# Embedding bags and MLP: indices of two tables first, the other ten inside later halves, compares in pieces

**Trace summary.** One profiled execution on the slowest core, in us unless ns is written; L12 is line 12 of the kernel. 1 busy time (PEld: TensorE's weight loads), 2 busy tenths in 40 slices (PEclk: granted clock), 3 DMA queues, 4 the chain that ended last, 5 costly groups with the idle time before them and its releaser, 6 DMA issues.

```text
span 582.2 us, 16762 instructions
## 1 busy us (share of the span) xinstructions
PE 542.2 (93%) x6892; PEld 416.1 (71%) x6892; DVE 446.8 (77%) x430; ACT 416.2 (71%) x524; POOL 436.3 (75%) x331
## 2 busy tenths in 40 slices
PE   0429999999999999999999999999999999999998
PEld 0317788777778777777887887777787787777543
DVE  4896689689889699699699799798897898870300
ACT  3876788788788688789689698796887878860002
POOL 7787887888888788788788788888888887876000
PEclk9978999999999999999999999999999999999999
DMA  7231423423334233333323324234233333317000
GB/s 206 55 111 25 147 53 87 142 68 110 102 86 139 64 102 112 88 81 111 88 81 111 87 81 117 77 88 142 54 103 120 84 116 86 109 31 171 0 0 0
DMA packets 26364, 52.89 MB, mean 91 GB/s; under 512 B 8163, under 2 KB 9443, under 8 KB 26340
## 3 DMA queue, kind: packets, MB, share of 16 engines
q1 hardware_dynamic: 16100, 42.07, 23.2%
q0 software_dynamic: 10240, 10.51, 9.4%
HBM read 52.55 MB, written 0.00 MB: 90 GB/s over the span
## 4 chain that ended last, share of the span: by engine, by line
PE 57%; DVE 27%; issue 7%; ACT 7%; DMA 1%; SPq 0%; DVEq 0%
PE ps_sum L718 29%; PE ps_sum L728 15%; DVE rest L378 7%; PE ps_count L686 6%; DVE onehot_h L389 6%; DVE counts L413 5%; PE ps_count L789 5%; ACT onehot_h L545 5%; DVE onehot_q L389 5%; DVE lo L383 1%; ACT hi_mid L555 1%; PE ps_sum L817 1%; DMA idx_y<-in_r_idx 1%; ACT counts L563 1%; DVE bag_rows L463 1%
## 5 line engine op out<-in xcount | busy, mean ns | idle before, releaser
L306 POOL DMA_INDIRECT rows<-in_L_rec_emb,idx_rows x320 | 434.6, 1358 | 98.7 <-issue 97.2
L718 PE MATMUL ps_sum<-counts,hi_mid 128*128 128x258 fp8e3 x2352 | 298.5, 282 | 0.1
L718 PEld LDWEIGHTS ps_sum<-counts,hi_mid 128*128 128x128 bf16 x2352 | 221.3, 97 | 69.4 <-issue 20.9
L563 ACT ACTIVATE counts<-ps_count 128x490 int32<-128x490 f32 (+1 forms) x288 | 165.2, 687 | 53.2 <-PE ps_count L686 41.0
L728 PE MATMUL ps_sum<-counts,lo 128*64 128x258 fp8e3 x2352 | 157.6, 282 | 0.0
L728 PEld LDWEIGHTS ps_sum<-counts,lo 128*64 128x64 bf16 x2352 | 124.6, 109 | 17.3 <-issue 6.2
L413 DVE CAST counts<-ps_count 128x490 int32<-128x490 f32 x144 | 86.7, 647 | 59.9 <-PE ps_count L686 47.7
L545 ACT ACTIVATE onehot_h<-onehot_h,worth 128x4312 bf16<-128x4312 bf16 x23 | 89.5, 3889 | 28.5 <-DVE onehot_h L389 28.5
L383 DVE TENSOR_TENSOR lo<-rest 128x896 bf16<-128x896 f32 x84 | 91.7, 1092 | 2.9
L378 DVE TENSOR_TENSOR rest<-values 128x896 f32<-128x896 f32 x84 | 91.1, 1084 | 0.7
L555 ACT ACTIVATE hi_mid<-rest 128x896 bf16<-128x896 bf16 x84 | 80.4, 957 | 14.0 <-DVE rest L378 14.0
(11 more groups left out here) (43 smaller groups left out, 54.8 us busy)
## 6 DMA issues: line engine op xcount, KB each, us to landing
values<-in_L_rec_emb SPq DMA_DIRECT2D x84, 448.0 KB, 3.9
rows<-in_L_rec_emb,idx_rows POOLq DMA_INDIRECT x320
counts<-in_L_rec_W SPq DMA_DIRECT2D x2, 768.0 KB, 8.8
idx_y<-in_r_idx SPq DMA_DIRECT2D x2, 360.0 KB, 5.2
w<-in_L_rec_W SPq DMA_DIRECT2D x1, 512.0 KB
counts<-in_L_rec_W SPq DMA_DIRECT2D x1, 512.0 KB, 11.5
idx_in<-in_r_idx SPq DMA_DIRECT2D x1, 160.0 KB, 2.5
bias<-in_L_rec_b SPq DMA_DIRECT2D x1, 2.0 KB
```

The costliest lines, as they stand in the source:

```text
L306: nc.gpsimd.indirect_dma_start(rows[:, g % SLOTS, j, :], None, emb_rows, bass.IndirectOffsetOnAxis(ap=idx_rows[:, t - TG0, n, j:j + 1].bit ...
L563: last = nc.scalar.activation(counts[hb][:, :, 2 * s * BS + g:2 * (s * BS + n) - 1 + g:2], count_bank(t, hb, s)[g][:, 0:n * CH].rearrange( ...
L718: nc.tensor.matmul(ps_sum[hb][:, 0:BH], hi_mid[:, k, c, :, :].rearrange("p a d -> p (a d)"), count_bytes[hb][:, k * PC + c, 0:F, :], start ...
```

**Starting point.**

- median of 3 runs (lowest, highest): 583.92 us (583.36, 585.29)
- profiled execution: time, span: 583.99 us, 582.2 us
- granted TensorE clock, mean: 0.988
- PE busy: 542.2 us, 93%
- DVE (VectorE) busy: 446.8 us, 77%
- ACT (ScalarE) busy: 416.2 us, 71%
- POOL (GpSimd) busy: 436.3 us, 75%
- chain that ended last: PE 57%, DVE 27%, issue 7%, ACT 7%
- gathers (L306): 320, mean 1358 ns, idle before them 98.7 us, of it 97.2 issue

**Computes.**

```python
pooled = jax.vmap(lambda w, i: w[i].mean(axis=1), in_axes=(0, 1), out_axes=1)(emb, idx)
cat = pooled.reshape(B, -1)                 # 512 x 1024
h = jax.nn.relu(cat @ W0 + b0)              # 1024 -> 512
h = jax.nn.relu(h @ W1 + b1)                # 512 -> 256
out = h @ W2 + b2                           # 256 -> 1
return out[:, 0]
```

**Change tried.** The indices of tables 0 and 1 are loaded first, ahead of the gathered tables' indices, and the other ten behind them. Parts 1 and 2 of the indices are spread within halves 1 and 3, turned by TensorE within halves 2 and 4 (into ps_sum[1], which is free there) and made into q and h behind that. `idx_low` and `spread` move out of counts[1]; half 0's counts use three banks instead of two; `split(0, 0)` stands behind its first three keeps. The one-hots of h are compared in 3 pieces and those of q in 4. The gathered slots are summed at other halves (`slot_sums_in`), and the first halves of the loops are written out.

```diff
+    H_PIECES, Q_PIECES = (0, 8, 15, 22), (0, 6, 11, 17, 22)
...
-        return [g for g in range(NG) if min(-(-(66 * g + 22) // 41), NH) == u]
+        return [g for g in range(NG) if min(-(-(3 * g + 1) // 2), NH) == u]
...
-        def count_bank(t, hb, s):
-            return ps_count[s % 2 if isinstance(t, int) and t == 0 and hb == 0 else s % BANKS]
+        def count_bank(s):
+            return ps_count[s % BANKS]
...
-        INDEX_PARTS = ((0, 2, ps_sum[1]), (2, 7, ps_count[2][0]), (7, TD, ps_count[2][1]))
+        INDEX_PARTS = ((0, 2), (2, 7), (7, TD))
...
+            load_indices(0, INDEX_PARTS[0][1] * J, idx_landed)
             sp.dma_start(idx_in[:], bags[:, TG0 * J:T * J].rearrange("(n p) c -> p n c", p=P)).then_inc(gather_idx_landed, 16)
-            for h in range(2):
-                sp.dma_start(idx_y[64 * h:64 * h + 64, :, :],
-                             bags[h * (B - SHARED):h * (B - SHARED) + SHARED, 0:TD * J].rearrange("(y r) c -> y r c", r=R6)
-                             ).then_inc(idx_landed, 16)
+            load_indices(INDEX_PARTS[0][1] * J, TD * J, late_idx_landed)
...
             def one_hots(t, hb):
                 dve.wait_ge(counted, (2 * t + hb) * STEPS)
-                compare(onehot_h, index_h, CH, t, hb, 0, YP // 2).then_inc(onehot_h_made, 1)
-                compare(onehot_q, index_q, P, t, hb, 0, YP // 2).then_inc(onehot_q_made, 1)
+                for i, (t0, _) in enumerate(INDEX_PARTS):
+                    if t == t0 and hb == 0:
+                        dve.wait_ge(index_h_made, i + 1)
+                        dve.wait_ge(index_q_made, i + 1)
+                for y0, y1 in zip(H_PIECES, H_PIECES[1:]):
+                    last = compare(onehot_h, index_h, CH, t, hb, y0, y1)
+                last.then_inc(onehot_h_made, 1)
+                for y0, y1 in zip(Q_PIECES, Q_PIECES[1:]):
+                    last = compare(onehot_q, index_q, P, t, hb, y0, y1)
+                last.then_inc(onehot_q_made, 1)
...
             # VectorE, before the loop over halves
-            for i in (1, 2):
-                spread_indices(i)
+            for s in range(BANKS):
+                keep(0, 0, s)
             split(0, 0)
-            for s in range(STEPS):
+            for s in range(BANKS, STEPS):
                 keep(0, 0, s)
             one_hots(0, 1)
             for k in range(1, EARLY):
                 split(0, k)
-            find_qh(1)
-            find_qh(2)
-            dve.wait_ge(index_h_made, 3)
-            dve.wait_ge(index_q_made, 3)
...
                 keep_burst(2)
+                if (t, hb) == (0, 1):
+                    dve.wait_ge(late_idx_landed, 32)
+                if (t, hb) in ((0, 1), (1, 1)):
+                    spread_indices(t + 1)
+                if (t, hb) in ((1, 0), (2, 0)):
+                    find_qh(t)
                 if comparing:
                     one_hots((u + 2) // 2, (u + 2) % 2)
...
             # TensorE, within a half
                 for k in (1, 2, 3):
                     sum_lo(k)
+                if part is not None:
+                    turn_indices(part)
                 sum_hi_mid(4)
...
-            turn_indices(1)
-            turn_indices(2)
-            with pe.Fori(0, TD - 2) as t:
-                half(t, 0, (t, 1))
+            half(0, 0, (0, 1))
+            for t in (0, 1):
                 half(t, 1, (t + 1, 0))
-            half(TD - 2, 0, (TD - 2, 1))
+                half(t + 1, 0, (t + 1, 1), part=t + 1)
+            half(2, 1, (3, 0))
+            half(3, 0, (3, 1))
+            with pe.Fori(3, TD - 2) as t:
+                half(t, 1, (t + 1, 0))
+                half(t + 1, 0, (t + 1, 1))
```

More of the change, by code:

```diff
@@ L77, in embedding_bags_mlp @@
     QSHIFT = 10
+    assert H_PIECES[-1] == Q_PIECES[-1] == YP // 2
     assert all(int((v + 0.5) * 2 ** QSHIFT / CH) + r >> QSHIFT == v // CH for v in range(V) for r in (-1, 0, 1, 2))
@@ L133, in embedding_bags_mlp @@
         gathered_sum = sb("gathered_sum", [P, C, B], F32)
+        TS = 5
+        spread = gathered_sum[:].rearrange("p c b -> p (c b)")[:, 0:TS * P].bitcast(BF16).rearrange(
+            "p (k t c) -> p k t c", k=2, t=TS)
         identity = sb("identity", [P, P], F32)
@@ L149, in embedding_bags_mlp @@
         y = sb("y", [1, B], F32)
[L152 to L160, removed]
+        NI, NL = TS * 2 * YP, R6 * TS * J
+        scratch = dense_sum[:].bitcast(I32)[:, 3 * B:TU * B]
+        int_a, int_q = scratch[:, 0:NI], scratch[:, NI:2 * NI]
+        idx_low = scratch[:, 2 * NI:2 * NI + NL].rearrange("p (r n) -> p r n", r=R6)
+        assert 2 * NI + NL <= (TU - 3) * B and TS * P <= C * B
         late = counts[1 - (NH - 1) % 2][:].rearrange("p h x -> p (h x)").bitcast(F32)
@@ L174, in embedding_bags_mlp @@
         ps_y = ps_count[2][1]
-        def count_bank(t, hb, s):
-            return ps_count[s % 2 if isinstance(t, int) and t == 0 and hb == 0 else s % BANKS]
+        def count_bank(s):
+            return ps_count[s % BANKS]
         ps_h0 = [ps_count[0][0], ps_count[0][1], ps_count[1][0], ps_count[1][1]]
-        INDEX_PARTS = ((0, 2, ps_sum[1]), (2, 7, ps_count[2][0]), (7, TD, ps_count[2][1]))
+        INDEX_PARTS = ((0, 2), (2, 7), (7, TD))
+        assert all(t1 - t0 <= TS for t0, t1 in INDEX_PARTS)
         assert M0 == 4 and M1 == 2
         idx_landed = sem("idx_landed")
+        late_idx_landed = sem("late_idx_landed")
         gather_idx_landed = sem("gather_idx_landed")
@@ L243, in _, with load_indices @@
             bags = r_idx.rearrange("b t j -> b (t j)")
+            def load_indices(c0, c1, landed):
+                for h in range(2):
+                    sp.dma_start(idx_y[64 * h:64 * h + 64, :, c0:c1],
+                                 bags[h * (B - SHARED):h * (B - SHARED) + SHARED, c0:c1].rearrange("(y r) c -> y r c", r=R6)
+                                 ).then_inc(landed, 16)
+            load_indices(0, INDEX_PARTS[0][1] * J, idx_landed)
             sp.dma_start(idx_in[:], bags[:, TG0 * J:T * J].rearrange("(n p) c -> p n c", p=P)).then_inc(gather_idx_landed, 16)
-            for h in range(2):
-                sp.dma_start(idx_y[64 * h:64 * h + 64, :, :],
-                             bags[h * (B - SHARED):h * (B - SHARED) + SHARED, 0:TD * J].rearrange("(y r) c -> y r c", r=R6)
-                             ).then_inc(idx_landed, 16)
+            load_indices(INDEX_PARTS[0][1] * J, TD * J, late_idx_landed)
             def load_piece(t, k):
@@ L317, in gather_indices @@
                                         ALU.add).then_inc(gather_idx_made, 1)
-            dve.wait_ge(gather_idx_landed, 16)
-            gather_indices(TD)
-            gather_indices(TD + 1)
             def spread_indices(i):
-                t0, t1, _ = INDEX_PARTS[i]
+                t0, t1 = INDEX_PARTS[i]
                 c = slice(t0 * J, t1 * J)
-                nc.vector.tensor_scalar(idx_low[:, :, c], idx_y[:, :, c], 2 ** LOW - 1, None,
-                                        ALU.bitwise_and).then_inc(low_made, 1)
+                low = idx_low[:, :, 0:(t1 - t0) * J]
+                if i > 0:
+                    dve.wait_ge(turned, i)
+                nc.vector.tensor_scalar(low, idx_y[:, :, c], 2 ** LOW - 1, None, ALU.bitwise_and).then_inc(low_made, 1)
                 dve.wait_ge(low_made, i + 1)
+                if i == 0:
+                    dve.wait_ge(pads_zeroed, 1)
                 for g in range(2):
                     nc.vector.tensor_tensor(
-                        spread[:, 0, t0:t1, 64 * g:64 * g + F * J].rearrange("p t (f j) -> p f t j", f=F),
+                        spread[:, 0, 0:t1 - t0, 64 * g:64 * g + F * J].rearrange("p t (f j) -> p f t j", f=F),
                         idx_y[:, F * g:F * g + F, c].rearrange("p f (t j) -> p f t j", j=J),
-                        idx_low[:, F * g:F * g + F, c].rearrange("p f (t j) -> p f t j", j=J),
+                        low[:, F * g:F * g + F, :].rearrange("p f (t j) -> p f t j", j=J),
                         ALU.subtract).then_inc(spread_made, 1)
@@ L339, in _ @@
             spread_indices(0)
+            dve.wait_ge(gather_idx_landed, 16)
+            gather_indices(TD)
             dve.wait_ge(numbers_made, 2)
@@ L351, in find_qh @@
             def find_qh(i):
-                t0, t1, bank = INDEX_PARTS[i]
+                t0, t1 = INDEX_PARTS[i]
                 n = (t1 - t0) * 2 * YP
-                v = bank[:, 0:n]
+                v = ps_sum[1][:, 0:n]
                 dve.wait_ge(turned, i + 1)
@@ L413, in keep @@
                 nc.vector.tensor_copy(counts[hb][:, :, 2 * s * BS + 1:2 * (s * BS + n):2],
-                                      count_bank(t, hb, s)[1][:, 0:n * CH].rearrange("p (y h) -> p h y", h=CH)
+                                      count_bank(s)[1][:, 0:n * CH].rearrange("p (y h) -> p h y", h=CH)
                                       ).then_inc(kept[1], 1)
@@ L437, in _ @@
             first_one_hots()
-            for t in range(TD + 2, T):
```

(62 more changed lines are left out.)

**Forecast.** TensorE was taken to bound the table halves, some 20.8 us apiece, and to starve at the front. Terms -16 + 1.6 + 4 + 2 gave about -8 us, so 576 us, range 569 to 581.5 us.

**Effect.** Faster: a run takes 1.2% less time than it did.

The changed kernel took 577.25 us (median of 4 runs, 576.41 to 578.17) against 584.27 us before (583.36 to 585.29): 7.0 us less, ratio 0.988 with a 95% interval of 0.9856 to 0.9904.

What follows compares the result with a forecast made beforehand.

Steps and rivals of the forecast that it cites:

- Half 1's counts start about 16 us earlier: Front, before half 1's first counts: they start near 26.8 us instead of 42.75 us, about -16 us.
- The smaller load saves 3.8 us: Head of the front chain: two tables' indices load first, first index step near 3.9 us instead of 7.75 us, -3.8 us.
- The index work in later halves costs 5.6 us: 1.6 on TensorE and about 4 by VectorE's lateness: Halves 0 to 4: turning in halves 2 and 4, 0.8 us each, +1.6; spreading, q/h and just-in-time splits, about +4 us.
- The pieces cost 2 us: Compares in every half: extra pieces take 0.4 us of VectorE per half, felt only where TensorE waits for weighed one-hots, +2 us.
- GpSimd's gathers finish earlier, have 13 us of slack before the second turn of the bags, and so are worth nothing at the end: GpSimd, held up by long compares, finishes gathers earlier; with some 13 us of slack, no gain at the end.
- VectorE falls behind in every half, 587 us: All 23 halves: VectorE late by 0.7 us in each, 16 us, eating the gain, near 587 us; chance of slower 0.07.

**Why the prediction came out right, and which of its steps missed.**

Main cause: the gain is made before the second half's counts. TensorE had stood still for 11.2 us until the indices of all twelve tables were turned and split; now those of two tables are enough, and half 1's first counts start at 26.74 us instead of 42.75 us, 16.0 us earlier. Half 0 (table 0's first half) ends 18.0 us earlier. Of that, 6.6 us are given back in halves 1 to 5 by the index work moved there, and 3.8 us over the later halves, where VectorE's compares now go in pieces. That leaves 7.6 us in the traces and 7.0 us by the medians (584.27 to 577.25 us).

The forecast of 576 us came close partly by luck. Misses in its sum cancel: half 0 gained 2.0 us more than the 16 us forecast, the index work cost 6.6 us and not 5.6, the later halves 3.8 us and not 2. And what it said of the gathers holds only because the change has the compares in pieces, to which the forecast gave a cost and no worth.

- **Half 1's counts start about 16 us earlier.** Right: 16.0 us in the traces. The first index step comes 3.8 us earlier (3.96 instead of 7.75 us); from it to the compares for half 1 it is 16.3 us instead of 19.4; and from those compares to the counts 6.5 us instead of 15.6. So the largest part, 9.1 us, is what no longer stands between the compares and the counts: the wait until all twelve tables had their `index_h`, which VectorE made behind three splits. Half 0 then ends 18.0 us earlier, and the sum had no term for the last 2.0 us. The first counts and the products with `lo` behind them took 1.41 and 1.72 us before and take 0.87 and 1.02 us after: the granted clock was 0.50 from 36 to 42 us and 0.67 from 42 to 52 us before, behind the 11.2 us stop, and is 1.00 from 26 to 48 us after. Over the whole kernel little of this shows: in two of fifteen runs of the kernel before it was 1.00 in the mean, and they took 583.22 and 583.40 us, less than 1 us below the median of 583.99.
- **The smaller load saves 3.8 us.** The first index step came 3.8 us earlier. With the early load alone in the kernel before, that step stood at 4.65 us and the time fell by 2.9 us (583.99 to 581.13). So the load is about a fifth of the 16 us; the third bank and the index parts that leave the front were not tested apart.
- **The index work in later halves costs 5.6 us: 1.6 on TensorE and about 4 by VectorE's lateness.** Somewhat more: halves 1 to 5 take 111.2 us where the kernel before takes 104.6, and with that work left out of the changed kernel they take 104.9 us and the kernel 571.0 us. Its division was off. From the start of 42 products with `lo` to the products behind them it is 3.0 us with the turning in between and 2.6 us without, so turning took 0.4 us each time, not 0.8. The most of the rest is TensorE's waiting for the weighed one-hots, the longest of it in half 3: they came 2.87 us late, TensorE's granted clock was 0.50 between 94 and 97 us, and the counts and `lo` products there took 1.41 and 1.72 us again.

In the trace of the changed kernel, that wait (timeline), and the busy time of the engines with the granted clock (behind POOL's) in stretches around it:

```profile
93.95 1.41 PE L721 MATMUL ps_count<-onehot_h,onehot_q 60*128 60x98 bf16 x30 [2.87 <-ACT onehot_h L572]
...
95.29 1.72 PE L765 MATMUL ps_sum<-counts,lo 128*64 128x258 fp8e3 x14
```
```profile
88.00:91.00 3.00, 3.00 (x38) 2.25 (x32) 3.00 (x5) 0.99 (x1) 2.39 (x3) 1.00 0.62 219
91.00:94.00 3.00, 0.13 (x3) 0.05 (x4) 3.00 (x4) 2.98 (x2) 2.39 (x3) 0.93 0.09 16
94.00:97.00 3.00, 3.00 (x45) 2.29 (x46) 2.97 (x4) 2.68 (x5) 2.39 (x3) 0.50 0.18 35
97.00:100.00 3.00, 3.00 (x28) 2.46 (x27) 2.29 (x3) 1.90 (x2) 2.39 (x3) 1.00 0.29 40
```

- **The pieces cost 2 us.** Mis-sized. VectorE's advance per pair of compares was near the forecast (5.65 us in pieces, 5.30 us whole), but the pieces alone, put into the kernel before, made it 3.7 us slower (583.99 to 587.73), and TensorE's seven waits for the weighed one-hots grew by 3.4 us in all. That is 0.5 us a wait for 0.35 us more of VectorE in each half; why it is more was not tested. In the changed kernel TensorE has six such waits from half 6 on, of 1.14 to 1.33 us, where the kernel before has five of 0.67 to 0.84 us; with the compares whole again halves 6 to 14 take 187.8 us, as in the kernel before, and not 189.2 us.
- **GpSimd's gathers finish earlier, have 13 us of slack before the second turn of the bags, and so are worth nothing at the end.** This step failed. The look was at the tail, while the rows are needed all along: each slot is summed by VectorE at a fixed place in its order, and a sum whose rows have not landed holds up the keeps behind it. The change moved those places to earlier halves, let the halves begin up to 18 us earlier, and, by a move that the diff above leaves out, let the gathers begin 9 us later (12.93 instead of 3.88 us), since the second gathered table's row numbers are now made behind the first one-hots. With the compares whole again in the changed kernel, VectorE waited 41.3 us for rows, TensorE 7.6 us for VectorE's keeps, and the kernel took 584.74 us, no faster than before. So within this change the pieces are worth 7.5 us by the medians, although alone they cost 3.7 us. In the changed kernel VectorE never waits for rows, which is why the forecast's nothing did not show in the time.
- The price need not be paid that way. With whole compares and the slot sums at their old places the kernel took 574.6 us, less than the change. With whole compares, the new places and the gathers started at 5.49 us it took 578.97 us: the late start of the gathers explains a part of the loss, and their pace, too slow for the new places, is what is left for the rest.
- **VectorE falls behind in every half, 587 us**, the way to the other side, did not come about: after half 4 the waits for the weighed one-hots came in seven halves, 1.0 to 1.33 us each.

Why the pieces quicken the gathers can be read in two traces. Two gathers under a whole pair of compares of the kernel before, and the next one:

```profile
226.76 2.38 DVE L389 TENSOR_TENSOR onehot_h<-number,index_h 128x4312 bf16<-128x4312 bf16 x1
227.11 2.85 POOL L306 DMA_INDIRECT rows<-in_L_rec_emb,idx_rows  x1 [0.30 <-issue]
...
229.06 3.08 DVE L389 TENSOR_TENSOR onehot_q<-number,index_q 128x5632 bf16<-128x5632 bf16 x1
...
230.26 2.69 POOL L306 DMA_INDIRECT rows<-in_L_rec_emb,idx_rows  x1 [0.31 <-issue]
...
233.26 0.95 POOL L306 DMA_INDIRECT rows<-in_L_rec_emb,idx_rows  x1 [0.30 <-issue]
```

And four under the compares in pieces (41.92 to 47.65 us) of the changed kernel:

```profile
42.28 1.42 POOL L318 DMA_INDIRECT rows<-in_L_rec_emb,idx_rows  x1 [0.30 <-issue]
...
44.00 1.26 POOL L318 DMA_INDIRECT rows<-in_L_rec_emb,idx_rows  x1 [0.30 <-issue]
...
45.56 1.30 POOL L318 DMA_INDIRECT rows<-in_L_rec_emb,idx_rows  x1 [0.30 <-issue]
...
47.17 1.30 POOL L318 DMA_INDIRECT rows<-in_L_rec_emb,idx_rows  x1 [0.30 <-issue]
```

A gather that takes 0.94 or 0.95 us undisturbed lasts under a compare until some 0.8 us behind the end of that VectorE instruction (229.96 against 229.14 us and 232.95 against 232.14 us), so short instructions let it through sooner. The Trainium skill, "SBUF — State Buffer", section "Who interferes with whom", says that a VectorE instruction with two SBUF inputs contends with a GpSimd instruction that reads SBUF; the compares have two SBUF inputs, the gathers read their row numbers there, and the trace agrees (2.85 and 2.69 us against 0.94). It also says that `tensor_reduce` never contends on trn2; by that rule, too, the trace agrees: a gather that began at 215.34 us, within a slot sum from 214.13 to 216.56 us of the kernel before, took 0.94 us.

**What to carry to other kernels.**

When a chain at the front keeps the main engine idle, let it carry only what the next step needs, and price the deferred work at the halves that receive it: here 18.0 us gained by the end of half 0, 6.6 us given back. When stages start earlier, look at every stream that runs at its own pace beside them, and at each place where an engine in order takes from it, not at the tail alone. And test bundled parts both ways: the pieces cost 3.7 us alone, were worth 7.5 us inside the change, and were not needed once the slot sums stood later.

**What the runs showed of the hardware.**

- Cutting each pair of compares into seven instructions brought down the mean gather on another engine from 1358 to 1170 ns, with nothing changed in the gathers: the hold-up follows the length of the single VectorE instruction, not VectorE's busy time, which rose from 446.8 to 455.0 us.
- An idle time of 2.87 us on TensorE was followed by a stretch at a granted clock of 0.50 (94 to 97 us), so its wait cost more than itself: 14 `lo` products took 1.72 us instead of 1.02 us, and 30 counting products 1.41 instead of 0.87 us. Waits of 1.0 to 1.33 us later in the same trace were followed by none such. But the length of a wait does not decide it alone. In the changed kernel with whole compares and the gathers started at 5.49 us, a wait of 2.77 us at the same place of half 3 was followed by a clock of 1.00 and by products at full speed, and the half took 23.5 us instead of 24.8 (timeline, then the busy time of the engines with the granted clock behind POOL's):

```profile
93.76 0.88 PE L722 MATMUL ps_count<-onehot_h,onehot_q 60*128 60x98 bf16 x30 [2.77 <-ACT onehot_h L573]
94.56 1.01 PE L766 MATMUL ps_sum<-counts,lo 128*64 128x258 fp8e3 x14
```
```profile
94.00:97.00 3.00, 3.00 (x55) 2.42 (x50) 2.94 (x5) 2.90 (x6) 2.39 (x3) 1.00 0.14 33
```
